# A routed state-space and expert kernel: DMA transposes replaced by TensorE and VectorE turns, the out projection split into fp16 halves, x loaded first

## What was changed

1. x is normed in fp32 and turned by TensorE into the PSUM banks of the projection; ScalarE takes the high half and VectorE the low half from there. The transposing DMAs are gone.
2. The rows of r are scattered as fp32. A tile is read by four plain DMAs, 32 partitions each, turned by VectorE in blocks of 32, and split into halves by ScalarE (high) and VectorE (low). w1's rows are permuted to match, before the launch.
3. The out projection multiplies fp16 halves of z and of the scaled W_out, three matmuls for one. The gating carries w_eff and a scale, and clip bounds and eps of the out norm carry that scale.
4. x of batch 0 is loaded first, then W_in; the setup is reordered, the first two batches' norms stand ahead of the grid, and the grid's offsets are new.

Cut to its core:

```diff
@@ grid @@
-    XB = 4
+    XB = 3
+    XA = 4
+    B32 = 32
+    QUADS = P // B32
-        "load_x": 0, "stats_x": 5, "root_x": 7, "norm_x": 8, "high_x": 11, "low_x": 13, "turn_x": 14,
-        "project_0": 19, "bias": 22, "projected_0": 22, ... "unproject_0": 28, ... "scatter_2": 53,
+        "load_x": 0, "stats_x": 16, "root_x": 20, "norm_x": 21, "turn_x_0": 22, "turn_x_1": 24, "high_x_0": 25,
+        "high_x_1": 25, "low_x_0": 26, "low_x_1": 26, "project_0": 26, ... "unproject_0": 39, ... "scatter_2": 64,
-    WEIGHTS_AT = {"load": 14, "squares": 19, "scale": 22, "low": 24}
-    WEIGHTS_EVERY = 7
-    TILES_IN_STEP = [0, 0, 0, 0, 0, 2, 3, 3, 4, 3, 4, 4, 3, 4, 4, 4, 7, 7, 19]
-    TILES_FROM = 18
+    WEIGHTS_AT = {"load": 30, "squares": 37, "scale": 39, "low": 42}
+    WEIGHTS_EVERY = 6
+    TILES_IN_STEP = [0, 0, 0, 2, 4, 4, 4, 4, 4, 3, 4, 3, 5, 4, 3, 5, 4, 4, 14]
+    TILES_FROM = 59
+    AHEAD = {"load_x": 2, "stats_x": 2, "root_x": 1, "norm_x": 1,
+             "turn_x_0": 1, "turn_x_1": 1, "high_x_0": 1, "high_x_1": 1, "low_x_0": 1, "low_x_1": 1}
+    TURN_AHEAD, HIGH_AHEAD, LOW_AHEAD = 3, 3, 2
@@ SyncE @@
-            sp.dma_start(wi[:, :, :], w_in_t.rearrange("(k p) n -> p k n", p=P)).then_inc(s_wi, 16)
+            load_x(0)
+            for dst, given in ((wi[:, :, :], w_in_t.rearrange("(k p) n -> p k n", p=P)), (gin[:, :], g_in),
+                               (bin_[:, :], bias_in)):
+                sp.dma_start(dst, given).then_inc(s_wi, 16)
...
-            def turn_x(b):
-                sp.wait_ge(s_xlo, b + 1)
-                if b >= 1:
-                    sp.wait_ge(s_proj, 2 * NC * b)
-                for c in range(CT):
-                    sp.dma_start_transpose(xT[:, :, c * P:(c + 1) * P], xpair[:, c, :]).then_inc(s_xT, 16)
...
-                if j >= XB:
-                    sp.wait_ge(s_hid, 2 * (j - XB + 1))
+                if j >= XA:
+                    sp.wait_ge(s_turn, j - XA + 1)
-                sp.dma_start_transpose(xt[i], placed[bass.ds(at, TT), 0:D].bitcast(F16)).then_inc(s_xt[i], 16)
+                for q in range(QUADS):
+                    sp.dma_start(xa[i][q * B32:(q + 1) * B32, :, :, :].rearrange("t b k d -> t b (k d)"),
+                                 placed[bass.ds(at, TT), q * KD * B32:(q + 1) * KD * B32].bitcast(F32)
+                                 .rearrange("(b t) w -> t b w", t=B32)).then_inc(s_xa[i], 16)
@@ GpSimd @@
-                pool.wait_ge(s_rlo, b + 1)
+                pool.wait_ge(s_r, CT * (b + 1))
@@ ScalarE @@
-            def high_x(b):
-                act.wait_ge(s_xhat, CT * (b + 1))
-                if b >= 1:
-                    act.wait_ge(s_xT, 16 * CT * b)
-                act.copy(xpair[:, :, 0:D], xhat[:]).then_inc(s_xhi, 1)
+            def high_x(b, k):
+                act.wait_ge(s_xturn, KD * b + k + 1)
+                act.copy(xT[:, k, :], PG[k][:, :]).then_inc(s_xhi, 1)
-            def high_r(b):
...
+            def z_high(b):
+                act.wait_ge(s_z, b + 1)
+                if b >= 1:
+                    act.wait_ge(s_omm, CT * b)
+                act.copy(zpair[:, 0, :, :], gate[:]).then_inc(s_zhi, 1)
+            def rows_high(j):
+                act.wait_ge(s_turn, j + 1)
+                if j >= XB:
+                    act.wait_ge(s_hid, 2 * (j - XB + 1))
+                act.copy(xt[j % XB][:, 0:KD, :], xtf).then_inc(s_xth, 1)
@@ VectorE @@
-                dve.tensor_tensor(gate[b % 2][:], xs[:], gate[b % 2][:], ALU.mult).then_inc(s_z, 1)
+                for c in range(NC):
+                    ins = dve.scalar_tensor_tensor(out=gate[:, c, :], in0=xs[:, c, :], scalar=w_z[:, c:c + 1],
+                                                   in1=gate[:, c, :], op0=ALU.mult, op1=ALU.mult)
+                ins.then_inc(s_z, 1)
+            def z_low(b):
+                dve.wait_ge(s_zhi, b + 1)
+                dve.tensor_tensor(zpair[:, 1, :, :], gate[:], zpair[:, 0, :, :], ALU.subtract).then_inc(s_zlo, 1)
-            def x_low(b):
-                dve.wait_ge(s_xhi, b + 1)
-                dve.tensor_tensor(xpair[:, :, D:DATA], xhat[:], xpair[:, :, 0:D], ALU.subtract).then_inc(s_xlo, 1)
-            def r_low_rows(b):
-                dve.wait_ge(s_rhi, b + 1)
-                dve.tensor_tensor(r_low[b % 2], r[:], r_high[b % 2], ALU.subtract).then_inc(s_rlo, 1)
+            def x_low(b, k):
+                dve.wait_ge(s_xhi, KD * b + k + 1)
+                dve.tensor_tensor(xT[:, KD + k, :], PG[k][:, :], xT[:, k, :], ALU.subtract).then_inc(s_xlo, 1)
+            def rows_turned(j):
+                dve.wait_ge(s_xa[j % XA], 16 * QUADS * (j // XA + 1))
+                if j == 0:
+                    dve.wait_ge(s_w1_l, E)
+                else:
+                    dve.wait_ge(s_xtl, j)
+                dve.transpose(xtf.rearrange("p k (b t) -> p b k t", t=B32), xa[j % XA][:, :, :, :]).then_inc(s_turn, 1)
+            def rows_low(j):
+                dve.wait_ge(s_xth, j + 1)
+                dve.tensor_tensor(xt[j % XB][:, KD:2 * KD, :], xtf, xt[j % XB][:, 0:KD, :],
+                                  ALU.subtract).then_inc(s_xtl, 1)
@@ TensorE @@
                 for c in range(2 * h, 2 * h + 2):
+                    cs, out_ap = slice(c * P, (c + 1) * P), PU[:, (c % 2) * D:(c % 2 + 1) * D]
                     for k in range(NC):
-                        ins = pe.matmul(PU[:, (c % 2) * D:(c % 2 + 1) * D],
-                                        gate[b % 2][:, k, c * P:(c + 1) * P], wo[:, k, :],
-                                        start=(k == 0), stop=(k == NC - 1))
+                        pe.matmul(out_ap, zpair[:, 0, k, cs], woh[:, k, :], start=(k == 0), stop=False)
+                        pe.matmul(out_ap, zpair[:, 0, k, cs], wol[:, k, :], start=False, stop=False)
+                        ins = pe.matmul(out_ap, zpair[:, 1, k, cs], woh[:, k, :], start=False, stop=(k == NC - 1))
+            def turn_x(b, k):
+                pe.wait_ge(s_xhat, CT * (b + 1))
+                if b >= 1:
+                    pe.wait_ge(s_projc, 2 * NC * b - 1 + k)
+                for c in range(CT):
+                    ins = pe.transpose(PG[k][:, c * P:(c + 1) * P], xhat[:, c, k * P:(k + 1) * P], ident[:])
+                ins.then_inc(s_xturn, 1)
```

More of the change, by code:

```diff
@@ L21 @@
 X_SCALE = float(1 << X_SCALE_LOG)
+Z_SCALE_LOG = 13
+Z_SCALE = float(1 << Z_SCALE_LOG)
 SECTIONS = 12
@@ L120, in thirds_left @@
         return [divmod(t, 3) for t in range(3 * NT - behind, 3 * NT)]
+    TURN_AHEAD, HIGH_AHEAD, LOW_AHEAD = 3, 3, 2
+    turned_with, high_with = {}, {}
+    load_order, load_from = [], 0
+    for j in range(NT):
+        earliest = placed_by[j] * SECTIONS + AT["scatter_2"] + 3
+        turn = max(3 * j - TURN_AHEAD, 0, min(t for t, at in third_at.items() if at >= earliest + 1))
+        high = max(turn, 3 * j - HIGH_AHEAD)
+        low = max(high, 3 * j - LOW_AHEAD)
+        assert low <= 3 * j, j
+        turned_with.setdefault(turn, []).append(("turn", j))
+        turned_with.setdefault(low, []).append(("low", j))
+        high_with.setdefault(high, []).append(j)
+        load_from = max(load_from, third_at[3 * max(0, j - 3)], earliest)
+        load_order.append((load_from, 3 * j, "rows", j))
+        load_order.append((max(load_from, third_at[3 * max(0, j - 1)]), 3 * j + 6, "weights", j))
     load_after = {}
[L123 to L126, removed]
+    for at, _, load, j in sorted(load_order):
+        load_after.setdefault(at, []).append((load, j))
     x_v = x.rearrange("b (c p) d -> b p c d", p=P)
@@ L374, in build @@
         s_tb = [sem(f"s_tb{i}") for i in range(TB)]
-        s_xt = [sem(f"s_xt{i}") for i in range(XB)]
+        s_xa = [sem(f"s_xa{i}") for i in range(XA)]
+        s_turn = sem("s_turn")
+        s_xth = sem("s_xth")
+        s_xtl = sem("s_xtl")
         s_hid = sem("s_hid")
@@ L488, in _ @@
                     load_w2(e)
+                for b in due("store", at):
+                    store_out(b)
                 for b in due("load_x", at):
                     load_x(b)
[L491 to L496, removed]
+                for load, j in load_after.get(at, ()):
+                    (load_tile if load == "rows" else load_weights)(j)
             for i in range(NX):
@@ L1073, in tile_third @@
                     y_low(j, 1)
+            input_stats(0)
+            setup = Chain(dve, s_setup)
+            dve.wait_ge(s_wi, 48)
+            for k in range(KD):
+                dve.tensor_scalar(wig[:, k, :], wi[:, k, :], gin[:, k:k + 1], None, ALU.mult).then_inc(s_wi_gain, 1)
+            dve.wait_ge(s_ssm, 48)
+            setup.step(dve.tensor_scalar(ssm_t[:], alog[:], -5.0, 0.0, ALU.max, ALU.min))
+            setup.step(dve.tensor_tensor(ssm_v[:], bmat[:], cmat[:], ALU.mult))
+            setup.step(dve.tensor_reduce(wsum[:], ssm_v[:], AX_X, ALU.add))
@@ new lines, in _ @@
+            setup.step(dve.tensor_scalar(wsum[:], wsum[:], 0.1, None, ALU.mult))
```

(108 more changed lines are left out.)

344 lines of the change are left out of this document (154 added, 190 removed), and 8 rows, old and new, of the table AT.

## What the kernel has to compute

```python
def _L0_attn_ref(x, W_in, W_out, A_log, B, C, ln_in_g, ln_in_b, ln_out_g, ln_out_b):
    x_norm = layer_norm(x, ln_in_g, ln_in_b)
    x_proj = jnp.clip(x_norm @ W_in.T, -5.0, 5.0)          # W_in: 768 x 256
    x_ssm, gate = jnp.split(x_proj, 2, axis=-1)
    A = jnp.clip(-jnp.exp(jnp.clip(A_log, -5.0, 0.0)), -2.0, -0.01)
    decay = A * 0.9
    def step(h, x_t):
        h = h * decay + x_t[:, :, None] * B[None] * 0.1
        h = jnp.clip(h, -5.0, 5.0)
        y = jnp.clip(jnp.einsum('bid,id->bi', h, C), -5.0, 5.0)
        return (h, y)
    _, ys = jax.lax.scan(step, h0, jnp.swapaxes(x_ssm, 0, 1))
    out = jnp.swapaxes(ys, 0, 1) * jnp.tanh(gate) @ W_out.T  # W_out: 256 x 384
    return layer_norm(jnp.clip(out, -5.0, 5.0), ln_out_g, ln_out_b)

def _L0_ffn_ref(hidden_states, w1, w2, router_w):            # 8 experts, 2 per token
    x = hidden_states.reshape(-1, 256)
    probs = jax.nn.softmax(x @ router_w.T, axis=-1)
    topk_w, sel = jax.lax.top_k(probs, 2)
    combine = (jax.nn.one_hot(sel, 8) * topk_w[..., None]).sum(axis=1)
    h = jnp.einsum('td,eid->tei', x, w1)                     # w1: 8 x 1024 x 256
    y = h[..., 512:] * jax.nn.silu(h[..., :512])
    return jnp.einsum('tei,ehi,te->th', y, w2, combine)      # w2: 8 x 256 x 512

x = x + _L0_attn_ref(_layernorm(x), ...)
x = x + _L0_ffn_ref(_layernorm(x), ...)
```

## The kernel as it stood

| | |
|---|---|
| median of 3 runs | 992.97 us (991.82 to 993.13) |
| profiled execution, its own time | 992.44 us |
| its span in the profile | 990.6 us |
| mean granted TensorE clock | 0.953 |
| TensorE busy | 864.9 us (87%), 6711 matmuls |
| VectorE busy | 631.8 us (64%) |
| ScalarE busy | 530.8 us (54%) |
| GpSimd busy | 518.1 us (52%) |
| chain that ended last | PE 48%, DVE 17%, POOL 9%, ACT 9%, issue 8% |

### One profiled run, no edit

The page is one execution under the profiler, slowest core; times in us unless marked ns, Lnnn a source line. Parts: engine busy times, 40 slices in busy tenths (PEclk is TensorE's granted clock), DMA queues, the critical chain, the costliest instruction groups (busy, mean ns, idle before and its releaser), DMA issues.

```text
span 990.6 us, 23587 instructions
## 1 busy us (share of the span) xinstructions
PE 864.9 (87%) x6711; PEld 694.1 (70%) x6711; DVE 631.8 (64%) x1669; ACT 530.8 (54%) x873; POOL 518.1 (52%) x454
## 2 busy tenths in 40 slices
PE   2467467669999999999999999999989997999994
PEld 2234244247788787878787777878878886888883
DVE  3476887878778778777678776775653542334441
ACT  1665756635756656565656656546444443444442
POOL 0112645536577675766677675655364562444333
PEclk9987778779999999999999999999999998999997
DMA  5565446346485664856565665655355566434530
GB/s 177 127 184 135 151 112 184 93 85 143 94 125 124 97 136 78 161 105 108 110 115 129 98 138 83 116 83 97 56 105 78 88 110 129 59 54 64 68 45 1
DMA packets 192728, 105.14 MB, mean 106 GB/s; under 512 B 138208, under 2 KB 186208, under 8 KB 192608
## 3 DMA queue, kind: packets, MB, share of 16 engines
q1 hardware_dynamic: 157568, 60.98, 27.6%
q0 software_dynamic: 35040, 42.63, 26.4%
HBM read 23.11 MB, written 46.88 MB: 71 GB/s over the span
## 4 chain that ended last, share of the span: by engine, by line
PE 48%; DVE 17%; POOL 9%; ACT 9%; issue 8%; DVEq 3%; DMA 2%; SPq 2%; ACTq 1%; POOLq 0%
PE PU L1161 9%; PE HB L1251 7%; PE HB L1252 7%; PE HB L1254 7%; PE HB L1266 4%; PE HB L1270 4%; PE HB L1268 4%; POOL out L560 3%; POOL rstd L541 3%; DVE xs L869 2%; DVE gate L875 2%; DVE stage L1044 2%; DVEq L1039 2%; DVE stats L762 2%; ACT r L604 2%
## 5 line engine op out<-in xcount | busy, mean ns | idle before, releaser
L560 POOL DMA_INDIRECT out<-stage,tb x142 | 231.7, 1632 | 235.9 <-ACT stage L692 188.0
L1251 PE MATMUL HB<-stage,w1h 128*128 128x256 f16 x1136 | 280.3, 274 | 6.7 <-DMA stage<-placed_rows 6.3
L1252 PE MATMUL HB<-stage,w1h 128*128 128x256 f16 x1136 | 280.4, 274 | 0.0
L1044 DVE SCALAR_TENSOR_TENSOR stage<-HB,up_scale,stage 128x512 f32<-128x512 f32 x142 | 106.5, 750 | 201.1 <-ACT stage L675 161.8
L1254 PE MATMUL HB<-stage,w1l 128*128 128x256 f16 x1136 | 217.7, 273 | 0.0
L531 POOL DMA_INDIRECT placed_rows<-rbuf,slot x128 | 167.7, 1310 | 74.8 <-DVE rbuf L1006 39.9
L683 ACT CAST stage<-stage 128x512 f16<-128x512 f32 x142 | 87.6, 617 | 203.3 <-DVE stage L1044 200.2
L541 POOL TENSOR_TENSOR rstd<-var,mhalf 128x4 f32<-128x4 f32 x48 | 76.2, 1588 | 146.6 <-DVE var L773 82.4
L675 ACT ACTIVATE stage<-HB,w_inv 128x512 f32<-128x512 f32 x142 | 97.4, 686 | 98.7 <-PE HB L1254 85.3
L1251 PEld LDWEIGHTS HB<-stage,w1h 128*128 x1136 | 112.5, 99 | 26.0 <-issue 8.6
L1252 PEld LDWEIGHTS HB<-stage,w1h 128*128 x1136 | 111.5, 98 | 17.9
(11 more groups left out here) (172 smaller groups left out, 1211.7 us busy)
## 6 DMA issues: line engine op xcount, KB each, us to landing
xb<-x SPq DMA_DIRECT2D x16, 512.0 KB, 5.1
stage<-w_t SPq DMA_DIRECT2D x8, 1024.0 KB, 6.0
xb<-bout POOLq DMA_DIRECT2D x16, 512.0 KB, 6.2
out<-xb SPq DMA_DIRECT2D x16, 512.0 KB, 3.6
stage<-w_t SPq DMA_DIRECT2D x8, 512.0 KB, 6.5
placed_rows<-pad_row SPq DMA_DIRECT2D x9, 266.0 KB, 5.1
out<-stage,tb POOLq DMA_INDIRECT x142, 3.9
placed_rows<-rbuf,slot POOLq DMA_INDIRECT x128
```

The source lines that it names most:

```text
L560: pool.indirect_dma_start(out=out_rows, out_offset=bass.IndirectOffsetOnAxis(ap=tb_token[n][:, g, :], axis=0), in_=y_out[i][:, g, :], in_o ...
L1044: dve.scalar_tensor_tensor(out=act_tile[:, cs, :], in0=up_bank(j, h)[:, :].rearrange("p (k q) -> p k q", k=2), scalar=up_scale[:, bass.ds( ...
L1251: pe.matmul(out_ap, w1h[:, k, cols], xt[i][:, k, :], start=(k == 0), stop=False)
L1252: pe.matmul(out_ap, w1h[:, k, cols], xt[i][:, KD + k, :], start=False, stop=False)
```

## Forecast, written ahead of the run

The prediction took TensorE to bound most of the kernel, with a gap at the start. From 993 us it took 20 and 7, added 5 for 971, then gave back 5 at the end: 966 us, range 940 to 996.

## Measured

Change in run time: -0.78%.

The changed kernel takes 985.53 us (median of 4 runs, 984.99 to 986.32) against 993.05 us for the kernel before on the same chip: a ratio of 0.9922 (95% interval 0.9905 to 0.9939), 7.5 us faster. The forecast was 966 us, 27 us faster. The profiled execution has a span of 983.2 us against 990.6, a mean granted clock of 0.931 against 0.953, and these busy times: TensorE 874.7 us (864.9 before), VectorE 730.0 (631.8), ScalarE 575.6 (530.8), GpSimd 499.2 (518.1).

The account below looks back on a forecast made before the run.

Parts of the forecast that it names:

- the price of the later tiles: Order of the grid: tiles start 17 steps later, said to cost little if the earlier start holds, +0 us.
- The start: Setup up to the first projection: it would begin near 18 us instead of 38.58, taking about 20 us off the path.
- The out projection: TensorE's work: 384 fp32 matmuls, 159 us, become 1152 fp16 ones, 128 us, a gain of 31 us.
- the turns of x: TensorE's work: turning x adds 128 fp32 turns, 21 to 37 us, taken as 24.
- VectorE's load: Overlap of batches and tiles: about +110 us of VectorE work, share from 78% to about 91%, waits on TensorE +5 us.
- The drained end: End of the kernel: fewer tiles left there may give back 5 us.

## Afterwards

### Why the direction was right and the size wrong

**The outcome.** The change made the kernel 7.5 us faster (ratio 0.9922, 0.9905 to 0.9939) where the forecast had 27. Two parts pay. x loaded first, with the setup reordered and x turned on TensorE, lets the first projection begin at 21.0 us instead of 38.6; holding it back again by 13.7 us cost 13.1. The out projection in fp16 halves pays 16 us; with it put back into one fp32 product the kernel took 1001.9 us against 985.5. Together that is about 33 us. Some 25 of them are lost again. The part that the traces and a run show most plainly is that the expert tiles begin 22.2 us later behind the first projection than before: in the kernel before, a delay of all tiles cost 0.54 us for each microsecond, which makes this an estimated 12 us. The turns of x cost 3, and VectorE's 98 us of added work costs as well, but how much of the rest is its own is not shown.

**The step that failed: the price of the later tiles. The forecast said: "the tiles also start 17 steps of the grid later, which costs little if the earlier start holds: +0".** Ten of the 17 steps are a delay against the batches, as the first projection itself moved by 7. The earlier start held for the batches and was lost ahead of the tiles. Before, the first tile began 174.4 us behind the first projection (212.95 - 38.58), after the change 196.6 us behind it (217.57 - 20.97): 22.2 us more, so that in time from the launch the first tile came 4.6 us later in spite of the lead. The third batch's projection still had 23.3 us of lead (75.66 against 98.96); 19 of them were gone when its tokens were placed (175.38 against 179.70), and from there 9 us more than before passed until the first tile. The forecast looked at how full TensorE is from 300 us on and concluded that a lead stays a lead. But until the first tile TensorE works at its batches alone, 139.8 busy of 217.6 us at a mean granted clock of 0.74, and a longer stage of that kind returns only part of its length. Delaying the tiles of the kernel before by one whole batch put its first tile 33 us later and cost 17.7 us, 0.54 for one. By that price the 22.2 us cost an estimated 12 us (10 to 14 by the interval of that run, 1.0152 to 1.0204). It is an estimate: in the changed kernel the tiles could not be moved without disturbing the order, and the one try did so (3 steps sooner, with the scatters up to 4 steps sooner, took 1018 us).

**The start, forecast at 20 us.** 17.6 us were won. The mechanism was right: before, a queue of loads until 10.0 us, the bias matmuls, the weight scaling, x's norm and the transposing DMA (3.19 us, until 38.53) stood one behind the other. Now the load that the chain goes through has landed at 7.6 us, x is normed beside the weight scaling and turned on TensorE at 12.4 us, and the last pieces ahead of the first projection are TensorE's own setup: 24 matmuls for the bias (4.92 us) and the sum of squares of the out projection's weights.

**The out projection, forecast at 31 us of TensorE time, and the turns of x at 24: net -7.** The sum took 384 records of fp32 at 415 ns, 159 us, against 1152 fp16 matmuls. The 415 ns are the mean of overlapping records, whose group was busy for 99.9 us only, and both counts were off. There are 16 x 4 x 3 = 192 fp32 products, each of which stands in the trace as two records, and 576 fp16 matmuls. The rate of following matmuls at the full clock shows in the timelines, of the kernel before:

```profile
450.43 2.86 PE L1161 MATMUL PU<-wo,gate 128*128 128x256 f32 x12 [1.30 <-DVE gate L875]
453.12 0.27 PE L1251 MATMUL HB<-stage,w1h 128*128 128x256 f16 x1
```

and of the changed one:

```profile
462.50 0.27 PE L1253 MATMUL PU<-woh,zpair 128*128 128x256 f16 x1
462.61 0.27 PE L1254 MATMUL PU<-wol,zpair 128*128 128x256 f16 x1
462.72 0.27 PE L1255 MATMUL PU<-woh,zpair 128*128 128x256 f16 x1
...
464.46 0.27 PE L1351 MATMUL HB<-stage,w1h 128*128 128x256 f16 x1
```

Six fp32 products took 453.12 - 450.43 = 2.69 us, 0.448 each; the same six as 18 fp16 matmuls took 464.46 - 462.50 = 1.96 us, 0.109 each. That is 0.73 us for half a batch, 23 us for 32 halves at the full clock, not 31. An fp32 product thus costs 4.1 fp16 ones. The Trainium skill, FP8 and Floating Point Precision, section TensorE Precision Notes, says that true FP32 takes four passes through the array; the trace agrees with 4.1. The counting error did little harm, since the turns of x were put too high too: doubling them added 12 us of TensorE busy time, not 24, and 3.3 us at the end. By what they did to the end, 16 us gained and 3 lost, the two together gave 13 us where the forecast had 7.

**VectorE's load, forecast as some waits on TensorE, +5 us.** The size of the load was right (631.8 to 730.0 us, +98 against the forecast's +110), and so, nearly, was its share in the overlap (84.7% from 300 to 400 us, 89% from 500 to 600, against 91%). Its price looks too low. Turning each tile twice, 50 us more of VectorE, cost 14 us; leaving out most of the low halves of the tiles, some 34 us less, gave 5. Once the tiles run VectorE is not the busiest engine, yet among these three kernels TensorE's busy time between 300 and 700 us falls from 395.1 to 392.0 to 385.5 us as VectorE's rises from 324.9 to 339.2 to 351.7. Outside the out projection VectorE gained about 72 us (98 less the 26.5 that went when that projection was put back). At 0.15 us (5.1 / 34) for each microsecond this would be some 11 us, at 0.28 (14 / 50) some 20, both estimates. The kernels before and after do not show so much directly: between 300 and 700 us TensorE was busy 392.35 us before, with 292.35 us of VectorE, and 391.95 after, and behind the first tile its idle time was 33.5 us before and 30.7 after.

A sum of the parts is no check of this term. Some 17 us for the start (17.6 at the measured 13.1 for 13.7), 16 for the out projection and 6 for the wait of the next paragraph make 39 us gained; 12 for the late tiles and 3 for the turns of x make 15 lost; the measured 7.5 then leaves 16 or 17 us for VectorE and everything else. That lies between 11 and 20, but it is a remainder.

**The drained end, forecast at -5 us.** A gain of that size came, by another way than the smaller number of tiles, so the agreement is luck. The kernel before lost time to one wait of TensorE for a tile behind 700 us, and these are that wait, the two waits of the queue that reads the tiles ahead of it, and the timeline around them:

```profile
PE HB L1251 <- DMA stage<-placed_rows: 6.3, 1, 6.3
SPq L477 <- DMA placed_rows<-pad_row: 4.0, 1, 4.0
SPq L456 <- DMA placed_rows<-rbuf,slot: 2.4, 1, 2.4
```

```profile
802.18 1.24 SPq L478 DMA_TRANSPOSE stage<-placed_rows  x1
...
812.95 8.76 SPq L459 DMA_DIRECT2D placed_rows<-pad_row  x8
826.50 1.26 SPq L478 DMA_TRANSPOSE stage<-placed_rows  x1
...
829.88 0.39 PE L1251 MATMUL HB<-stage,w1h 128*128 128x256 f16 x1 [6.26 <-DMA stage<-placed_rows]
```

and of the changed kernel:

```profile
796.18 9.06 SPq L501 DMA_DIRECT2D placed_rows<-pad_row  x8
809.39 1.89 SPq L519 DMA_DIRECT2D xa<-placed_rows  x4
```

Before, no tile was read between 802.18 and 826.50 us: the queue waited for the last batch's rows to be scattered (2.4 us), stored eight blocks of padding rows (8.76 us) and waited for them to land (4.0 us). The transposing read that followed took 3.25 us in the chain. After the change the padding goes 17 us sooner, the next read follows at 809.39 us, and TensorE does not wait: from 800 to 900 us it is busy 100.00 of 100 us instead of 93.74. So the wait went mainly because the last rows and their padding come sooner. That the transposing DMA is gone can have given at most its 3.25 us there, and no run tried the two apart.

**The granted clock.** Before the tiles it fell further in the changed kernel (0.74 on average up to the first tile against 0.83), and it is tempting to put the loss there: TensorE's busy time rose by 9.8 us although its work fell. With filler matmuls in the waits of that stage the clock rose from 0.68 to 0.78 between 40 and 160 us. The Trainium skill, TensorE: Matmul & The Clock Gate, Part 1, says that the default state is throttled and activity releases it; the rise of the clock with the filler agrees. The kernel then took 989.5 us, slower and not faster. The batches pass through a chain of all engines there, about 38.4 us for each (36.3 before), and matmuls that run slower may mostly fill time in which TensorE would wait. But the filler was itself in the way, so a share of the clock in the loss is not ruled out.

**What stays open.** How the loss divides between late tiles, VectorE and the rest: the price of the delay was measured in the kernel before, and VectorE's in neighbours of the changed one. Nor was it tried whether VectorE's load also delays the first tile. Up to there it is the busiest engine (167.3 us of 217.6, before 147.2 of 212.9). With the out projection put back in fp32 it had 10 us less in that stretch and the batches still came 39.2 us apart, but TensorE then had more work. Why the placing of the third batch's tokens comes 19 us later behind its projection was read from the grid (33 steps from projection to placing for 27) and not tried alone.

### What to carry to other kernels

A lead at the start is worth its length only if the stage that fills the bottleneck engine starts sooner too: follow one item from its first instruction to the first of the full stage, in both orders, before a lead is put into the sum. Price a change of order by whole periods of the pipeline; a shift by part of a period measures the new neighbours instead (68 us here against 17.7). VectorE, 80 to 90% busy beside a nearly full TensorE, cost 0.15 to 0.28 us here for each microsecond of its work that was added or taken away; a forecast that puts such a term near nothing needs a reason.

### What the runs showed of the hardware that was not expected

- An fp32 matmul of 128x256 stands in the trace as two records of 0.224 us; 12 records took 2.69 us. Who counts records as matmuls doubles the number of products.
- A turn of a 128x128 fp32 block on TensorE stands as one record, and VectorE's turn of 128x512 fp32 in blocks of 32 takes 704 to 711 ns, about as long as a subtraction of that shape (685 ns).
- TensorE can be much busier and hardly later: 120 added matmuls of 512 columns before the tiles raised its busy time by 17.9 us (892.6 against 874.7) and cost 2.8 us.
